# A gated delta recurrence on VectorE: the beta-gate factor moves into the first product, the value becomes a 17th column of the row sum

**Profiler page.** How to read it: one execution, slowest core, us unless ns; L and a number is a source line. 1 busy time by engine, 2 the same in 40 slices (tenths; PEclk the granted TensorE clock), 3 DMA queues, 4 the chain that set the end, 5 groups by cost and what they waited for, 6 DMA issues and landing times. The chain is left out here.

```text
span 2061.4 us, 32407 instructions
## 1 busy us (share of the span) xinstructions
PE 1478.6 (72%) x8866; PEld 1273.3 (62%) x8866; DVE 1867.1 (91%) x6193; ACT 858.7 (42%) x2352; POOL 1631.2 (79%) x1367
## 2 busy tenths in 40 slices
PE   6676787788742676675756548888888898878738
PEld 6565676677632565564645437777777777757636
DVE  2789999999997999999998978999999999998980
ACT  4444545555531432333323235555553443324303
POOL 5469988898886778787878688978988898887851
PEclk9887778878865887787877759999899999979867
DMA  8655336532364556855557421243123311211110
GB/s 184 152 132 116 75 73 143 120 90 55 84 135 116 147 119 149 191 129 131 115 135 192 113 46 53 61 114 88 52 56 101 83 45 50 62 50 45 41 43 20
DMA packets 307225, 201.30 MB, mean 98 GB/s; under 512 B 176482, under 2 KB 295972, under 8 KB 307044
## 3 DMA queue, kind: packets, MB, share of 16 engines
q1 hardware_dynamic: 288772, 168.42, 33.1%
q0 software_dynamic: 15616, 30.55, 7.3%
q10 hardware_dynamic: 2656, 0.26, 0.1%
HBM read 127.58 MB, written 71.60 MB: 97 GB/s over the span
## 5 line engine op out<-in xcount | busy, mean ns | idle before, releaser
L823 POOL TENSOR_TENSOR rp<-S,qs 128x2048 f32<-128x2048 f32 x113 | 513.5, 4544 | 140.1 <-DVE S L1132 105.3
L1132 DVE SCALAR_TENSOR_TENSOR S<-S,gwin,bank 128x256 f32<-128x256 f32 x1024 | 486.6, 475 | 1.1
L1126 DVE TENSOR_TENSOR bank<-nu,bank 128x256 f32<-128x256 f32 x1024 | 435.4, 425 | 1.1
L1116 DVE TENSOR_REDUCE bank<-prod 128x16 f32<-128x256 f32 x1024 | 434.1, 424 | 1.1
L1111 DVE TENSOR_TENSOR prod<-S,bank 128x256 f32<-128x256 f32 x1024 | 427.5, 417 | 0.5 <-DVE nu L1121 0.3
L1721 PE MATMUL bank<-region 128*128 128x128 f32 x2048 | 286.4, 300 | 0.0
L1721 PEld LDWEIGHTS bank<-region 128*128 128x128 f32 x2048 | 272.6, 214 | 16.0 <-issue 15.6
L831 POOL TENSOR_TENSOR r<-rp 128x1024 f32<-128x1024 f32 x113 | 274.7, 2431 | 7.1
L1732 PE MATMUL bank<-region 128*128 128x256 f32 x1024 | 238.4, 387 | 4.1 <-DVE region L1099 4.1
L1121 DVE SCALAR_TENSOR_TENSOR nu<-bank,gwin,win_v 128x16 f32<-128x16 f32 x1024 | 239.5, 234 | 1.1
L1619 PE MATMUL bank<-xaT,wqkvg 128*128 128x128 f32 (+1 forms) x1792 | 232.1, 287 | 8.8 <-ACT xaT L1330 8.4
(11 more groups left out here) (157 smaller groups left out, 2473.2 us busy)
## 6 DMA issues: line engine op xcount, KB each, us to landing
qkv_d<-stg SPq DMA_DIRECT2D x64, 384.0 KB, 3.2
region<-in_L_ffn_w_gate SPq DMA_DIRECT2D x64, 192.0 KB
region<-in_L_ffn_w_up SPq DMA_DIRECT2D x64, 192.0 KB
region<-in_L_ffn_w_down SPq DMA_DIRECT2D x64, 192.0 KB
region<-in_L_attn_x SPq DMA_DIRECT2D x16, 512.0 KB, 7.5
region<-in_L_attn_x SPq DMA_DIRECT2D x32, 256.0 KB, 4.7
xw_d<-region SPq DMA_DIRECT2D x32, 256.0 KB, 4.1
acc_d<-region SPq DMA_DIRECT2D x32, 256.0 KB, 4.5
```

Source lines behind the costliest of these rows:

```text
L823: g.tensor_tensor(rp[:, :, :].rearrange("p (a v) d -> p a v d", v=DH), S[h][:, lo:lo + HS].rearrange("p t s (v d) -> p (t s) v d", v=DH), ...
L1116: m[G] = mark(v.tensor_reduce(kS[:, G], prod[:, G].rearrange("p (v d) -> p v d", v=DH), AX.X, ALU.add))
L1126: m[G] = mark(v.tensor_tensor(outer.rearrange("p (v d) -> p v d", v=DH), nu[:, G].unsqueeze(2).to_broadcast([P, DH, DH]), key(s, G), ALU.m ...
L1132: ins = v.scalar_tensor_tensor(S[h][:, s, G], earlier(h, s, G), gwin[:, I // NB2 & 1, G, 1, t:t + 1], outer, ALU.mult, ALU.subtract)
```

**Starting point.**

| | before |
|---|---|
| time, median of 3 | 2058.99 us |
| the profiled execution: its time, its span | 2063.19 us, 2061.4 us |
| VectorE (DVE) busy | 1867.1 us, 91% |
| GpSimd (POOL) busy | 1631.2 us, 79% |
| TensorE (PE) busy | 1478.6 us, 72% |
| ScalarE (ACT) busy | 858.7 us, 42% |
| mean granted TensorE clock | 0.819 of full speed |

**Task.**

```python
q = (x @ Wq) * Dh ** -0.5;  k = x @ Wk;  v = x @ Wv
k = k / (norm(k) + 1e-6)                  # per head
b = sigmoid(x @ Wb);  g = sigmoid(x @ Wg)
def step(S, q, k, v, b, g):               # 512 steps, one after the other
    S  = S * g
    kS = einsum('bhk,bhkv->bhv', k, S)
    S  = S + b * einsum('bhk,bhv->bhkv', k, v - kS)
    return S, einsum('bhk,bhkv->bhv', q, S)
```

**Patch.**

- The first product becomes a three-operand instruction, (state x gate factor) x key, and is written into the window of the values, into 16 columns that end just ahead of the value of the step. Values now lie in rows of 16 + 64 columns; the first 16 are room for the products of the first steps.
- The row sum runs over 17 columns, the 16 products and the value, and its result is `nu`; the separate instruction `step_nu` of before is gone. The values come negated out of the projection's copy.
- Each group has its own `outer` and its own copy of the keys, in a PSUM bank each; keys are copied for eight steps at a time, not four.
- A front tile uses one PSUM bank instead of two: TensorE does the query and key columns, ScalarE copies them out, then TensorE does value and gate columns in the same bank and ScalarE copies those.
- The loop on VectorE handles a block of eight tiles before both groups are finished, not two.
- Projections are stored in three DMAs and the gates in two for each front tile (before: one and one); windows are ordered (sequence, half, head).
- Norm scratch buffers are merged into one.

```diff
-            def step_prod(h, s, G, at, m):
+            def products_of(I, s, G):
+                t = I % NB2 * ST + s
+                return vwin[:, I // NB2 & 1, G, :, t:t + DH], vwin[:, I // NB2 & 1, G, :, t:t + DH + 1]
+
+            def step_prod(I, h, s, G, at, m):
...
-                m[G] = mark(v.tensor_tensor(prod[:, G].rearrange("p (v d) -> p v d", v=DH),
-                                            earlier(h, s, G).rearrange("p (v d) -> p v d", v=DH), key(s, G), ALU.mult))
-
-            def step_read(G, m):
-                dve.wait_ge(vch, m[G])
-                m[G] = mark(v.tensor_reduce(kS[:, G], prod[:, G].rearrange("p (v d) -> p v d", v=DH), AX.X, ALU.add))
+                t = I % NB2 * ST + s
+                m[G] = mark(v.scalar_tensor_tensor(products_of(I, s, G)[0], earlier(h, s, G).rearrange("p (v d) -> p v d", v=DH),
+                                                   gwin[:, I // NB2 & 1, G, 0, t:t + 1], key(s, G), ALU.mult, ALU.mult))
 
             def step_nu(I, s, G, m):
                 dve.wait_ge(vch, m[G])
-                t, par = I % NB2 * ST + s, I // NB2 & 1
-                m[G] = mark(v.scalar_tensor_tensor(nu[:, G], kS[:, G], gwin[:, par, G, 0, t:t + 1], win[2][:, par, G, :, t],
-                                                   ALU.mult, ALU.subtract))
+                m[G] = mark(v.tensor_reduce(nu[:, G], products_of(I, s, G)[1], AX.X, ALU.add))
...
-            for I in range(0, NI, 2):
...
+            for k in range(NBLK):
...
-                at = {"S": [None, (rec_done, I * 2 + 2)], "key": [stage_keys(I, 0, G) for G in range(2)]}
+                at = {"S": [None, (rec_done, k * NB2 * 2 + 2)], "key": [stage_keys(k * NB2, G) for G in range(2)]}
                 m_ = [0, 0]
-                for h in range(2):
-                    body(I + h, h, at, m_)
+                for I in range(k * NB2, (k + 1) * NB2):
+                    body(I, I % 2, at, m_)
                 relink()
...
+            def front_qk(f, h):
+                pe.wait_ge(xaT_ready, f + 1)
+                for i in range(4):
+                    last = front_columns(h, i, FQ[:, i * P:(i + 1) * P])
+                last.then_inc(qk_done, 1)
+
+            def front_vg(f, h):
+                pe.wait_ge(qk_out, f - AHEAD * NB2 + 1)
+                for i in range(4, 7):
+                    last = front_columns(h, i, FQ[:, (i - 4) * P:(i - 3) * P])
                 last.then_inc(qkv_done, 1)
```

More of the change, by code:

```diff
@@ L169 @@
 LATE = 3
-FST = 2 * 16
+FST = 5 * 16
 WLD = 4 * 16
@@ L185, in sem @@
             return ctx.enter_context(nc.semaphore(name))
-        qkv_d = nc.dram_tensor("qkv_d", (NBLK, B, 6, P, BLK), F32, kind="Internal").ap()
-        gat_d = nc.dram_tensor("gat_d", (NBLK, B, 2, H, BLK), F32, kind="Internal").ap()
+        qkv_d = nc.dram_tensor("qkv_d", (NBLK, 3, B, 2, P, BLK), F32, kind="Internal").ap()
+        gat_d = nc.dram_tensor("gat_d", (NBLK, 2, B, H, BLK), F32, kind="Internal").ap()
         o_d = nc.dram_tensor("o_d", (NBLK - 1, B, 2, P, BLK), F32, kind="Internal").ap()
@@ L230, in layer @@
         xaT = [sb(f"xaT{i}", [P, DC, P])[:, :, :] for i in range(BUF)]
-        stg = [sb(f"stg{i}", [P, 2, 6, BLK])[:, :, :, :] for i in range(BUF)]
+        stg = [sb(f"stg{i}", [P, 3, 2, 2, BLK])[:, :, :, :, :] for i in range(BUF)]
         gst = [sb(f"gst{i}", [2 * H, P])[:, :] for i in range(BUF)]
-        win = [sb(f"win_{n}", [P, BUF, 2, DH, BLK]) for n in "qkv"]
+        win = [sb(f"win_{n}", [P, BUF, 2, DH, BLK]) for n in "qk"]
+        vwin = sb("vwin", [P, BUF, 2, DH, DH + BLK])
         gwin = sb("gwin", [P, BUF, 2, 2, BLK])
@@ L243, in layer @@
         S = [sb(f"S{h}", [P, ST, 2, S2]) for h in range(BUF)]
-        prod = sb("prod", [P, 2, S2])
         nu = sb("nu", [P, 2, DH])
@@ L335, in layer @@
         bank = [ctx.enter_context(nc.psum_tensor(f"bank{i}", [P, 512], F32)) for i in range(8)]
-        RB, FQ, FV, TB, LG, G0, G1, YB = bank
-        FRONT = (FV, FQ, FV)
+        R0B, FQ, R1B, TB, LG, G0, G1, YB = bank
+        RB = (R0B, R1B)
         def out_bank(i):
             return (YB, FQ)[i % 2] if i >= NO_FRONT else YB
[L342 to L349, removed]
+        FRONT0 = ((LG, FQ, YB), (TB, G0, G1))
+        outer = [RB[G][:, 0:S2] for G in range(2)]
+        kn = [RB[G][:, 256:256 + ST * DH].rearrange("p (t d) -> p t d", t=ST) for G in range(2)]
+        thr = [R1B[:, 416 + 8 * i:424 + 8 * i].rearrange("p (r c) -> p r c", c=2) for i in range(2)]
+        unit = R1B[:, 480:484]
+        sidx = R1B[:, 484:484 + RT]
         const_ld = sem("const_ld"); raw_ld = sem("raw_ld"); consts = sem("consts")
@@ L408, in layer @@
         acc_t = acc_d[0:TOK, :].rearrange("(q b k t) d -> k q b t d", q=NB2, b=2, t=BLK)
[L410 to L414, removed]
+        qkv_st = qkv_d.rearrange("k m (q b) g p t -> k q m p (b g) t", b=2)
+        gat_st = gat_d.rearrange("k w (q b) h t -> k q w h b t", b=2)
+        qkv_ld = qkv_d.rearrange("k m (s b) g (h d) t -> k m s (b g h) d t", s=2, h=P // DH)
+        gat_ld = gat_d.rearrange("k w (s b) h t -> k s w (b h) t", s=2)
+        o_st = o_d.rearrange("k (s b) g (h v) t -> k s (b g h) (v t)", s=2, h=P // DH)
         o_ld = o_d.rearrange("k (q b) g p t -> k q g p b t", b=2)
-        ol_st = ol_d.rearrange("n (s b) g (h v) t -> n s (g h) b (v t)", s=2, h=P // DH)
+        ol_st = ol_d.rearrange("n (s b) g (h v) t -> n s (b g h) (v t)", s=2, h=P // DH)
         ol_ld = ol_d.rearrange("n (q b) g p t -> n q g p b t", b=PB)
@@ L470, in window_loads @@
             key_in, rest_in = keys_in(k, s)[0], window_in(k, s)[0]
-            queue.dma_start(win[1][:, par, s].rearrange("p d t -> p (d t)"), qkv_ld[k, 1, s]).then_inc(key_in, 16)
-            queue.dma_start(win[2][:, par, s].rearrange("p d t -> p (d t)"), qkv_ld[k, 2, s]).then_inc(rest_in, 16)
+            queue.dma_start(win[1][:, par, s], qkv_ld[k, 1, s]).then_inc(key_in, 16)
+            queue.dma_start(vwin[:, par, s, :, DH:DH + BLK], qkv_ld[k, 2, s]).then_inc(rest_in, 16)
             for w in range(2):
                 queue.dma_start(gwin[:, par, s, w], gat_ld[k, s, w]).then_inc(rest_in, 16)
-            queue.dma_start(win[0][:, par, s].rearrange("p d t -> p (d t)"), qkv_ld[k, 0, s]).then_inc(rest_in, 16)
+            queue.dma_start(win[0][:, par, s], qkv_ld[k, 0, s]).then_inc(rest_in, 16)
         @block.sync
@@ L494, in front_store @@
                 done = f_stored[i] if k else first_st[q // (NB2 // 2)][i]
-                sp.dma_start(qkv_st[k, q], stg[i].rearrange("p b i t -> p (b i) t")).then_inc(done, 16)
-                sp.dma_start(gat_st[k, q], gst[i].rearrange("p (b t) -> p b t", b=2)).then_inc(done, 16)
+                for m in (1, 2, 0):
+                    sp.dma_start(qkv_st[k, q, m], stg[i][:, m].rearrange("p b g t -> p (b g) t")).then_inc(done, 16)
+                for w in range(2):
+                    sp.dma_start(gat_st[k, q, w], gst[i][w * H:(w + 1) * H, :].rearrange("p (b t) -> p b t", b=2)).then_inc(done, 16)
             def next_window(k, s):
@@ L789, in square_sums @@
                 pool.wait_ge(sq_ready, k * 2 + s + 1)
-                pool.wait_ge(root_ready, k)
+                pool.wait_ge(rk_ready, k)
                 n = DH * BLK // 2
@@ L805, in scale_values @@
                 pool.wait_ge(*window_in(k, s))
-                vw = win[2][:, k & 1, s]
+                vw = vwin[:, k & 1, s, :, DH:DH + BLK]
                 g.tensor_tensor(vw, vw, gwin[:, k & 1, s, 0].unsqueeze(1).to_broadcast([P, DH, BLK]),
@@ L1043, in key_factors, with stage_keys @@
                 dve.wait_ge(keys_ready, k * 2)
[L1044 to L1049, removed]
+                v.reciprocal(rk[:, :, :], n2[:, :, :]).then_inc(rk_ready, 1)
+            def stage_keys(L, G):
+                t0 = L % NB2 * ST
+                return mark(v.tensor_copy(kn[G], win[1][:, L // NB2 & 1, G, :, t0:t0 + ST].rearrange("p d t -> p t d")))
             def product(q, r):
@@ L1138, in step_state, with new_keys @@
                     at["S"][G] = (vch, mark(ins))
[L1140 to L1145, removed]
-            def step(I, h, s, at, m):
[L1149 to L1158, removed]
+            def new_keys(I, s, G, at):
+                if s == ST - 1 and I % NB2 != NB2 - 1:
+                    at["key"][G] = stage_keys(I + 1, G)
+            def step(I, h, s, at, m):
+                L, u = (I, s - 1) if s else (I - 1, ST - 1)
+                behind = s > 0 or I % NB2 > 0
+                step_prod(I, h, s, 0, at, m)
+                if behind:
+                    step_outer(u, 1, m)
                 step_nu(I, s, 0, m)
-                step_prod(h, s, 1, at, m)
+                if behind:
+                    step_state(L, L % 2, u, 1, at, m)
+                    new_keys(L, u, 1, at)
                 step_outer(s, 0, m)
-                step_read(1, m)
+                step_prod(I, h, s, 1, at, m)
                 step_state(I, h, s, 0, at, m)
-                new_keys(I, h, s, 0, at)
```

(96 more changed lines are left out.)

16 lines of the change are left out of this document (7 added, 9 removed).

**Outcome.** Run time went down by 2.5%.

The changed kernel takes 2009.29 us (median of 4 runs, 2006.25 to 2012.58), the kernel before, on the same chip, 2058.56 us: 49 us less, a ratio of 0.975 (95% interval 0.9732 to 0.9768).

The account below looks back on a forecast made before the run. VectorE was taken to bound the kernel wherever the recurrence runs. Net 78 us from the instructions, 12 from key copies and 12 from drains made about 100 us; about 80 was to arrive, giving 1979 us, range 1950 to 2018.

Parts of the forecast that it names:

- VectorE bounds the recurrence: In a late 200 us stretch VectorE is busy 198 us, so its savings shorten the kernel while GpSimd and TensorE keep up.
- Dropping the small instruction: In the recurrence, 1,024 `nu` instructions go, each taking 0.15 us of VectorE's chain: about 154 us saved.
- the dearer product: The recurrence's first product becomes like the state update, 475 ns against 417 ns: 59 us added in all.
- the 17th column: In the recurrence's row sum, one more column adds an estimated 0.017 us each time: 17 us in all.
- Half as many key copies: VectorE's key copies halve in number but each is twice as long: an estimated 12 us of 66 us off.
- fewer places where both groups are finished: Both groups finish at 8 places instead of 32, sparing 24 drains of an estimated half microsecond each: 12 us.
- A fifth to a quarter is lost: Of about 100 us less VectorE work, more waits on GpSimd and TensorE and an extra front-tile hand-over leave about 80 us.
- The split front tile: TensorE waits over 2 us in 48 later front tiles, VectorE inherits it: ending near 2070 us; slower given 0.06.

**Why the prediction was right, and where its size was off.**

The main cause of the measured 49 us: VectorE, the busiest engine of the recurrence, was given 93 us less to do (1867.1 to 1773.8 us busy), most of it through the instruction folded into the row sum. With the five instructions put back alone the kernel took 2039.0 us and VectorE 1847.8 us, so the fold is 74 us of VectorE work and 27 of the 49 us; the other 22 us came with the rest of the rearrangement. Of the 44 us of spared work that did not arrive, most was held back by GpSimd's in-order queue of readouts, gathers and scatters. With three adds of each GpSimd readout from the first expert tile on and all scatters (the DMAs that add the experts' results to rows in DRAM) left out, the changed kernel took 1931.7 us and the kernel before 2014.4 us: 83 us apart instead of 49. In the stage of the experts, tiles 18 to 35 of 64, the changed kernel was 6 us shorter than the kernel before with nothing left out, 8 us with the adds alone left out there, and 23 us with the scatters left out too. So the scatters had a part in it; whether by the wait for their landing or by their traffic on the DMA engines, no run parts.

- *VectorE bounds the recurrence, so its savings come off the end.* Right in direction, and where VectorE waits for nobody: there a tile of 8 steps fell from 26.7 to 25.2 us. It did not hold in the expert tiles (below).
- *Dropping the small instruction saves 0.15 us each, not its duration of 0.23 us; the dearer product and the 17th column give back some 76 us; net 78 us.* Right: 74 us measured. Starts stand 0.39, 0.33, 0.35 and 0.39 us apart now, 0.33, 0.33, 0.33, 0.39 and 0.15 us with five instructions. Counting durations would have promised 240 us for the dropped instruction.
- *Half as many key copies, each twice as long, and fewer places where both groups are finished, 24 us.* About right: VectorE had 19 us less than before when the five instructions were put back and these parts stayed. Counted from each start to the next, the copies are 9 us of it (44.9 to 36.1 us); their busy time as a group, 65.5 to 46.7 us, makes them look twice that.
- *A fifth to a quarter is lost, because GpSimd and TensorE would rise to 94 and 91% in a late 200 us stretch (1500 to 1700 us).* This step failed in its size: of 93 us, 49 arrived, so nearly half was lost. The late stretch did behave much so (184 and 181 us busy of 200 now, 92 and 90%), and the last stage, tiles 36 to 63 of 64, lost 15 of its 43 us; but the largest loss, 20 of 26 us, fell in the stage of the experts, which the prediction did not look at. There GpSimd was busy for only 461 of 594 us before, 78%, and still came close to setting the pace: in order, a tile's four gathers (they fetch the experts' rows for TensorE), its readouts and its four scatters, each of which waits for the one before to land, took 33.4 us against VectorE's 31.7. What hid this was a lead: gathers were issued 19 us before VectorE reached the tile that used them, and over ten tiles the lead ran down to 2 us. With VectorE at 30.0 us a tile the lead began at 14 us and was gone four tiles later, and VectorE then went at 32.9 us, for six tiles 197 us where the kernel before took 192. That the 49 us stood inside the range was luck in part: the range had been drawn wide to the slower side, and the stage of the experts was no part of its reckoning.
- *The split front tile (two turns on one PSUM bank) makes TensorE stand behind ScalarE's copies for over 2 us in each of 48 tiles, and the gain is eaten.* It did not happen: TensorE's matmuls of the front tiles waited 2.6 us in all for the copies between the two turns, among 11.3 us of idle time ahead of them (8.8 us before).

The Trainium skill ("Perfetto Trace Analysis", Identifying the Most-Contended Engine) takes the engine of highest occupancy as the one to improve, and calls the occupancy of GpSimd "a fair measure of how close you are to roofline". By the first of these the trace agrees, VectorE was the one; read as room for a faster VectorE, the second did not hold here, and the measurement decides: in the six expert tiles of the changed kernel where VectorE went at GpSimd's pace, GpSimd was busy for 156 of 197 us, 79%, since its waits stand in its own queue ahead of the work that others need.

**What to carry to other kernels.**

Price an instruction of a dense chain by the distance between starts, and fold a small one into a neighbour only after pricing what the neighbour becomes: here 154 us came off and some 80 went back on. Before a faster bottleneck is credited, compare the time per tile of every other engine's whole queue, waits included, with the new time per tile, stage by stage; the busy share hides in-order waits. And look at how much lead a producer has when a stage ends: one that ran down from 19 to 2 us over ten tiles says that the stage has two bounds some 2 us a tile apart, and that the second takes over as soon as the lead is gone.

**What the hardware showed beside.**

A copy of eight columns from SBUF to SBUF on VectorE, 0.17 us long in all four places before, took up to 2.27 us now. The timelines of VectorE and of GpSimd of the changed kernel at one of them:

```profile
229.25 1.22 DVE L1029 COPY var<-region 128x8 f32<-128x8 f32 x1
```

```profile
229.18 1.27 POOL L831 TENSOR_TENSOR r<-r 128x512 f32<-128x512 f32 x1
```

The copy ends within 0.03 us of the GpSimd instruction that began just ahead of it (229.25 + 1.22 and 229.18 + 1.27); the copy of 2.27 us at 165.92 likewise ends with a GpSimd instruction of 165.82 to 168.16. With the new timing two of the four fell onto such a neighbour, some 3 us in all. Three of the four copies before started some 0.02 us ahead of a GpSimd instruction, and kept their 0.17 us. The Trainium skill ("SBUF — State Buffer", Who interferes with whom) says that a copy and a GpSimd instruction can need the same pair of ports, and that the later one then stands until the first is done; the trace agrees, by these two ends. The recurrence's own instructions kept their durations (472 ns at most on the mean, none over 0.54 us): three of them read an operand in PSUM, and the row sum, which reads and writes SBUF alone, lasted 427 ns.
